# First attention: weighted sums as full-precision products over 32 columns, four heads in four column groups

## What was changed

`weigh` no longer multiplies whole groups. For each chunk of keys it issues four products, one for each head: 32 value columns of the context as it was loaded, times that head's 112 columns of probabilities, both as plain 32-bit floats in full precision, into 32 PSUM partitions of the head's own. The four heads of a group so go to four column groups of TensorE. The probabilities are copied to SBUF once, by ScalarE, in full; VectorE's subtraction for the low part is gone, and so are the high and low parts of the values (a copy on ScalarE and a subtraction on GpSimd for each batch). The result is one 128 x 112 tile, which ScalarE copies to `oT` in one instruction; VectorE's two copies are gone. The values are now read from the context buffer itself, until the end of a batch's last `weigh`; so there are three such buffers in place of two, loads of the context wait for that `weigh`, and the load of batch b + 2 stands behind the stores of keys and values in the queue. The first three chunks of phase B's weights, in place of two, go to these buffers ahead of phase B.

```diff
...
@@ -201,7 +202,7 @@
 
     with Memory(nc, "ab") as m:
         ab = {
-            "lead": m.sb("lead", [P, 2, KC * D]),
+            "lead": m.sb("lead", [P, CTX, KC * D]),
             "first": m.sb("first", [P, 2, DC, D], F32R),
             "stage": m.sb("stage", [P, STAGE_V + DC * TE]),
             "xres": m.sb("xres", [S, D]),
...
@@ -239,11 +241,10 @@
         x_mv = m.sb("x_mv", [S, 2])
         x_ve = m.sb("x_ve", [S, 1])
         x_rstd = m.sb("x_rstd", [S, 1])
-        v = [m.sb(f"v_{n}", [KP, 2, KC, D], F32R) for n in ("hi", "lo")]
         kT = [m.sb(f"kT_{n}", [P, 2, DC, TE], F32R) for n in ("hi", "lo")]
         qT = [m.sb(f"qT_{n}", [P, 2, G, S], F32R) for n in ("hi", "lo")]
         probs = m.sb("probs", [S, 2, 2, T])
-        pT = [m.sb(f"pT_{n}", [KP, 2, KC, HPG, S], F32R) for n in ("hi", "lo")]
+        pT = m.sb("pT", [KP, 2, KC, HPG, S])
         oT = m.sb("oT", [P, G, S])
         kn = m.sb("kn", [KP, D])
         squares = m.sb("squares", [KP, D])
...
@@ -316,11 +317,10 @@
         def _(sp):
             def load_ctx(b):
                 src = io["ctx"][b, :, :].rearrange("(c p) d -> p c d", p=KP)
-                if b >= 2:
-                    sp.wait_ge(v_split, b - 1)
-                    sp.wait_ge(kT_split, KC * (b - 2) + KC)
+                if b >= CTX:
+                    sp.wait_ge(out_ready, G * (b - CTX) + G)
                 for part in (slice(0, S), slice(S, KP)):
-                    sp.dma_start(ctx[part, b % 2, :, :], src[part, :, :]).then_inc(ctx_loaded[b % 2], 16)
+                    sp.dma_start(ctx[part, b % CTX, :, :], src[part, :, :]).then_inc(ctx_loaded[b % CTX], 16)
 
             def load_x(b):
                 if b:
@@ -384,19 +384,19 @@
             load_x(1)
             load_ug(0)
             load_ug(1)
+            load_ctx(2)
             sp.dma_start(signs[:, :], io["SU_ug"].rearrange("(a n) -> a n", a=1).broadcast_to([S, D])).then_inc(signs_loaded, 16)
             sp.wait_ge(w_split, 2)
             load_down(0)
 
             def load_lead(c):
 
-                sp.wait_ge(v_split, B - 1 + c)
-                sp.wait_ge(kT_split, KC * (B - 1 + c))
+                sp.wait_ge(out_ready, G * (B - CTX + c) + G)
                 for n in range(2):
                     sp.wait_ge(ug_stored[n], 16 * IC)
                 sp.wait_ge(down_stored, 16 * 13)
-                sp.dma_start(ab["lead"][:, c, 0:2 * D].rearrange("p (n d) -> p n d", n=2), io["wug"][c, :, :, :]).then_inc(lead_loaded, 16)
-                sp.dma_start(ab["lead"][:, c, 2 * D:3 * D], io["wdn"][c, :, :]).then_inc(lead_loaded, 16)
+                sp.dma_start(ab["lead"][:, (B + c) % CTX, 0:2 * D].rearrange("p (n d) -> p n d", n=2), io["wug"][c, :, :, :]).then_inc(lead_loaded, 16)
+                sp.dma_start(ab["lead"][:, (B + c) % CTX, 2 * D:3 * D], io["wdn"][c, :, :]).then_inc(lead_loaded, 16)
 
             def load_first():
                 sp.wait_ge(xr_stored, 32 * 5)
@@ -406,12 +406,12 @@
             for b in range(B + 1):
                 if b:
                     load_residual(b - 1)
-                if b + 2 < B:
-                    load_ctx(b + 2)
                 if b:
                     store_job(b - 1, 7)
                     store_values(b - 1, 2)
                     store_keys(b - 1)
+                if b and b + 2 < B:
+                    load_ctx(b + 2)
                 if b < B:
                     store_job(b, 1)
                     store_values(b, 0)
@@ -446,10 +446,6 @@
                 pool.wait_ge(x_shifted, b + 1)
                 pool.tensor_tensor(x_rstd[:, :], x_ve[:, :], keep["neghalf"][0:S, 0:1], ALU.pow).then_inc(x_scaled, 1)
 
-            def values_lo(b):
-                pool.wait_ge(v_hi, b + 1)
-                pool.tensor_tensor(v[1][:, b % 2, :, :], ctx[:, b % 2, :, :], f32(v[0][:, b % 2, :, :]), ALU.subtract).then_inc(v_split, 1)
-
             def key_norms(b, c):
                 t = KC * b + c + 1
                 pool.wait_ge(ssq_done, t)
...
@@ -527,10 +521,6 @@
                 act.wait_ge(ctx_turned, KC * b + c + 1)
                 src = shared[CTX_BANK[c]][:, 0:DC * KP].rearrange("p (c k) -> p c k", c=DC)
                 act.activation(kT[0][:, b % 2, :, c * KP:(c + 1) * KP], src, ACT.Copy).then_inc(kT_hi, 1)
-
-            def values_hi(b):
-                act.wait_ge(ctx_loaded[b % 2], 32 * (b // 2) + 32)
-                act.activation(v[0][:, b % 2, :, :], ctx[:, b % 2, :, :], ACT.Copy).then_inc(v_hi, 1)
 
             def query_hi(b):
                 act.wait_ge(q_turned, b + 1)
@@ -547,11 +537,11 @@
                                           accum_out=sums[:, b % 2, h:h + 1])
                 last.then_inc(probs_ready, 1)
 
-            def probs_hi(b, n):
+            def probs_copy(b, n):
                 act.wait_ge(turned_ready, PAIRS * b + n + 1 + 2)
                 g, half = n // 2, n % 2
-                act.activation(pT[0][:, g % 2, :, 2 * half:2 * half + 2, :].rearrange("p c j s -> p j c s"),
-                               turned[0:KP, :, 0:KC * S].rearrange("p j (c s) -> p j c s", c=KC), ACT.Copy).then_inc(pT_hi, 1)
+                act.activation(pT[:, g % 2, :, 2 * half:2 * half + 2, :].rearrange("p c j s -> p j c s"),
+                               turned[0:KP, :, 0:KC * S].rearrange("p j (c s) -> p j c s", c=KC), ACT.Copy).then_inc(pT_copied, 1)
 
             def square_keys(b, c):
                 t = KC * b + c
@@ -575,9 +565,7 @@
 
             def copy_out(b, g):
                 act.wait_ge(out_ready, G * b + g + 1)
-                for j in range(HPG // 2):
-                    last = act.activation(oT[rows(j), g, :], outp[rows(j), j * S:(j + 1) * S], ACT.Copy)
-                last.then_inc(out_copied, 1)
+                act.activation(oT[:, g, :], outp[:, 0:S], ACT.Copy).then_inc(out_copied, 1)
 
             def copy_job(b, n):
                 number, kind, u = job(b, n)
...
@@ -705,14 +689,6 @@
                 dve.wait_ge(masked, t)
                 dve.tensor_reduce(nmax[:, b % 2, 2 * n:2 * n + 2], score[0:S, :, 0:T], axis=AX.X, op=ALU.max, negate=True).then_inc(max_done, 1)
 
-            def probs_lo(b, n):
-                dve.wait_ge(pT_hi, PAIRS * b + n + 1)
-                g, half = n // 2, n % 2
-                heads = slice(2 * half, 2 * half + 2)
-                dve.tensor_tensor(pT[1][:, g % 2, :, heads, :].rearrange("p c j s -> p j c s"),
-                                  turned[0:KP, :, 0:KC * S].rearrange("p j (c s) -> p j c s", c=KC),
-                                  f32(pT[0][:, g % 2, :, heads, :]).rearrange("p c j s -> p j c s"), ALU.subtract).then_inc(pT_split, 1)
-
             def sum_keys(b, c):
                 dve.wait_ge(squared, KC * b + c + 1)
                 dve.tensor_reduce(ssq[:, :], squares[:, :].rearrange("p (g d) -> p g d", g=G), axis=AX.X, op=ALU.add).then_inc(ssq_done, 1)
@@ -722,12 +698,6 @@
                 dve.wait_ge(kt_turned, KC * b + c + 1)
                 dve.tensor_tensor(kn[:, :].rearrange("p (g d) -> p g d", g=G), shared[0][0:KP, :].rearrange("p (g d) -> p g d", g=G),
                                   rk[:, :].unsqueeze(2).broadcast_to([KP, G, P]), ALU.mult).then_inc(kn_done, 1)
-
-            def copy_out(b, g):
-                dve.wait_ge(out_ready, G * b + g + 1)
-                for j in range(HPG // 2, HPG):
-                    last = dve.tensor_copy(oT[rows(j), g, :], outp[rows(j), j * S:(j + 1) * S])
-                last.then_inc(out_copied_too, 1)
 
             def reciprocals(b):
                 dve.wait_ge(probs_ready, PAIRS * b + PAIRS + 1)
...
@@ -909,29 +872,25 @@
             def turn_probs(b, n):
                 t = PAIRS * b + n
                 pe.wait_ge(probs_ready, t + 1 + 1)
-                pe.wait_ge(pT_split, t + 1)
+                pe.wait_ge(pT_copied, t + 1)
                 for i in range(2):
                     for c in range(KC):
                         last = pe.transpose(turned[0:KP, i, c * S:(c + 1) * S], probs[:, n % 2, i, c * KP:(c + 1) * KP], ident[0:S, 0:S])
                 last.then_inc(turned_ready, 1)
 
             def weigh(b, g):
-                pe.wait_ge(pT_split, PAIRS * b + 2 * g + 2 + 1)
+                pe.wait_ge(pT_copied, PAIRS * b + 2 * g + 2 + 1)
                 pe.wait_ge(out_copied, G * b + g + 1)
-                pe.wait_ge(out_copied_too, G * b + g + 1)
                 pe.wait_ge(job_copied, G * b + g + 1)
-                if g == 0:
-                    pe.wait_ge(v_split, b + 1)
-                for n, (s, r) in enumerate(PASSES):
-                    for c in range(KC):
-                        last = pe.matmul(outp[:, 0:HPG * S], v[s][:, b % 2, c, g * P:(g + 1) * P],
-                                         pT[r][:, g % 2, c, :, :].rearrange("p j s -> p (j s)"),
-                                         start=n == 0 and c == 0, stop=n == len(PASSES) - 1 and c == KC - 1)
+                for c in range(KC):
+                    for j in range(HPG):
```

(46 more changed lines are left out.)

3 lines of the change are left out of this document (removed).

## The computation

```python
def _mha(q, k, v):                       # q: normalized x; k and v: both the context
    qh = q.reshape(B, Sq, HEADS, hd).transpose(0, 2, 1, 3)
    kh = k.reshape(B, Sk, HEADS, hd).transpose(0, 2, 1, 3)
    vh = v.reshape(B, Sk, HEADS, hd).transpose(0, 2, 1, 3)
    scores = jnp.einsum('bhqd,bhkd->bhqk', qh, kh) / math.sqrt(hd)
    ...
    attn = jax.nn.softmax(scores, axis=-1)
    out = jnp.einsum('bhqk,bhkd->bhqd', attn, vh)
    return out.transpose(0, 2, 1, 3).reshape(B, Sq, D)

x = x + jnp.tanh(g_xattn[0]) * _L0_xattn_ref(_layernorm(x, axis=-1), ctx_2048, ctx_2048)
```

## Baseline

| | before |
|---|---|
| median of 3 runs | 2349.1 us (2346.99 to 2350.01) |
| profiled execution | 2350.4 us |
| its span | 2348.7 us |
| TensorE busy in the span | 2196.4 us, 94% |
| TensorE weight loads | 1828.4 us, 78% |
| VectorE busy | 1434.5 us, 61% |
| ScalarE busy | 1250.7 us, 53% |
| GpSimd busy | 743.7 us, 32% |
| mean granted TensorE clock | 0.97 of full speed |

### Profiler output for the unedited kernel

The page is one execution under the profiler, slowest core; times in us unless marked ns, Lnnn a source line. Parts: engine busy times, 40 slices in busy tenths (PEclk is TensorE's granted clock), DMA queues, the critical chain, the costliest instruction groups (busy, mean ns, idle before and its releaser), DMA issues. The chain is left out here.

```text
span 2348.7 us, 36734 instructions
## 1 busy us (share of the span) xinstructions
PE 2196.4 (94%) x11992; PEld 1828.4 (78%) x11992; DVE 1434.5 (61%) x2711; ACT 1250.7 (53%) x3160; POOL 743.7 (32%) x828
## 2 busy tenths in 40 slices
PE   6999999999998999999987996999999997798998
PEld 4777777777776888888876884888888886686887
DVE  5666666767664434455445554777777774424897
ACT  4666666666664333344323433766677763213785
POOL 2442543543442000000002442555555554002352
PEclk9999999999999999999998998999999999898899
DMA  4423333443324601010004334232222221100111
GB/s 140 126 87 117 110 119 114 139 126 109 105 77 109 253 1 54 1 63 28 1 18 138 117 110 137 97 100 99 91 95 83 78 99 52 57 16 27 32 45 42
DMA packets 161346, 200.41 MB, mean 85 GB/s; under 512 B 63280, under 2 KB 101168, under 8 KB 160720
## 3 DMA queue, kind: packets, MB, share of 16 engines
q1 hardware_dynamic: 161232, 198.91, 26.5%
HBM read 124.99 MB, written 73.89 MB: 85 GB/s over the span
## 5 line engine op out<-in xcount | busy, mean ns | idle before, releaser
L1671 POOL TENSOR_TENSOR c_probs<-c_probs,c_rsum 112x375 f32<-112x375 f32 x256 | 213.1, 835 | 231.2 <-DVE c_rsum L1781 225.4
L1777 DVE TENSOR_REDUCE c_nmax<-c_score 112x1 f32<-112x375 f32 x256 | 136.2, 533 | 97.4 <-PE c_score L1847 97.4
L1227 DVE SCALAR_TENSOR_TENSOR b_hidden<-b_up,b_ug_scale,b_silu 128x512 f32<-128x512 f32 (+1 forms) x64 | 43.7, 683 | 213.0 <-ACT b_silu L1198 213.0
L1198 ACT ACTIVATE b_silu<-b_gate,b_ug_scale 128x512 f32<-128x512 f32 (+1 forms) x64 | 40.7, 636 | 249.9 <-PE b_up L1272 249.8
L1725 ACT ACTIVATE c_pT_hi<-c_turned 125x336 fp32r<-125x336 f32 x256 | 115.6, 452 | 108.0 <-PE c_turned L1855 108.0
L546 ACT ACTIVATE a_probs<-a_score,a_nmax 112x375 f32<-112x375 f32 x256 | 144.9, 577 | 50.1 <-DVE a_nmax L706 48.8
L553 ACT ACTIVATE a_pT_hi<-a_turned 125x672 fp32r<-125x672 f32 x128 | 94.1, 735 | 134.6 <-PE a_turned L915 134.6
L1396 POOL TENSOR_TENSOR q_x_ve<-q_x_mv,keep_ln_eps 128x1 f32<-128x1 f32 x14 | 2.7, 191 | 487.7 <-DVE q_x_mv L1473 487.7
L1718 ACT ACTIVATE c_probs<-c_score,c_nmax 112x375 f32<-112x375 f32 x256 | 148.2, 579 | 0.0
L884 PE MATMUL a_shared<-a_w_lo,a_kT_hi 128*125 128x512 f32 x384 | 134.6, 432 | 0.0
L1855 PEld LDWEIGHTS c_turned<-keep_ident,c_probs 112*125 112x125 f32 x768 | 121.7, 189 | 15.9 <-POOL c_probs L1671 7.0
(11 more groups left out here) (289 smaller groups left out, 6357.8 us busy)
## 6 DMA issues: line engine op xcount, KB each, us to landing
q<-q_qT SPq DMA_DIRECT2D x14, 1024.0 KB
c_q_raw<-q SPq DMA_DIRECT2D x16, 896.0 KB
k<-ab_stage SPq DMA_DIRECT2D x16, 752.0 KB, 4.9
c_k_raw<-k SPq DMA_DIRECT2D x16, 752.0 KB
v<-ab_stage SPq DMA_DIRECT2D x48, 250.0 KB
c_v_raw<-v SPq DMA_DIRECT2D x16, 750.0 KB
ab_lead<-in_ctx_dram SPq DMA_DIRECT2D x16, 672.0 KB
wug<-a_ug_turned SPq DMA_DIRECT2D x32, 256.0 KB, 3.8
```

What stands on the lines that cost most here:

```text
L1671: pool.tensor_tensor(probs[:, h % AHEAD, :], probs[:, h % AHEAD, :], rsum[:, p, h:h + 1].broadcast_to([S, T]), ALU.mult).then_inc(scaled, 1)
L1777: dve.tensor_reduce(nmax[:, p, h:h + 1], score[h % AHEAD][0:S, 0:T], axis=AX.X, op=ALU.max, negate=True).then_inc(max_done, 1)
```

## Forecast, written ahead of the run

TensorE was taken to bound phase A; from 2349 us, shorter sums save 67 us, the chain of a pair gives 12 us back and the start saves 1 us, giving 2293 us, range 2268 to 2325.

## Timing with the edit

Run time went down by 3.0%.

| | before | after |
|---|---|---|
| median | 2349.2 us (4 runs, 2346.99 to 2350.01) | 2279.4 us (4 runs, 2274.13 to 2281.86) |
| ratio to before | | 0.9701, 95% interval 0.9683 to 0.972 |
| span of the profiled execution | 2348.7 us | 2280.1 us |
| first matmul of phase B's gates starts at | 758.5 us | 689.6 us |
| last scores of the fourth block start at | 2323.8 us | 2255.1 us |

A forecast was written before the change was run, and what follows sets the result against it.

The forecast's parts named there:

- TensorE is the bound in phase A: Phase A, 30 to 660 us: TensorE busy 607 of 630 us, VectorE 430 and ScalarE 399, so a weighted sum's TensorE cost counts.
- the groups overlap less than fourfold: Weighted sums in phase A: four column groups overlap, 0.8 to 0.9 us a sum from 1.91, saving 67 us over 64.
- The work taken from VectorE, ScalarE and GpSimd was off the path: Phase A: relieving these engines pays only in shorter queues; the forecast counts 1 us, perhaps saved at the start.
- The chain of a pair: Phase A: scores, mask and maximum, exponentials, turn, copy; mostly not shortened, so TensorE waits for it, taking 12 us off the gain.
- The sum: Whole kernel: 2349 - 67 + 12 - 1, about 2293 us, with phases B to D unchanged.
- The strongest other way: Phase A sums: column groups do not overlap, each sum takes 2.2 us, kernel about 2369 us; chance of slower 0.10.

## Review

### Why the prediction was right about the total, and wrong about one part of it

The main cause of the gain is that TensorE, which is the bound of phase A, needs 0.71 us for a weighted sum in place of 1.91 us, because four small full-precision products run in four column groups at the same time. With the sums in one column group and nothing else altered, a sum took 2.42 us and the kernel 2364.8 us, slower than the 2349 us from which it came. The work that the change takes from the other engines is a second cause, nearly as large: from the changed kernel, going back to the wide products alone costs 45 us, and putting the other engines' work back alone costs 38 us.

- **TensorE is the bound in phase A.** Right. It is busy 611 of 630 us after, as it was 607 of 630 us before, and all of the gain lies ahead of phase B, which starts 68.9 us earlier.
- **A full-precision product of 112 columns costs 0.19 us of streaming, and the groups overlap less than fourfold, so that a sum takes 0.8 to 0.9 us.** The mechanism was right, the size was off: 0.71 us, 3.4 times less than the 2.42 us in one group, and 1.28 us with two groups. The 64 sums are 77 us shorter, not 67 us. One figure that led to it was worked out wrongly: by the column, six products of the scores come to 1.07 us and not 0.95 us, so they overlap more than was said (1.07 to 0.70 us). On the Trainium skill's page "TensorE: Matmul & The Clock Gate", section "Measured speedup vs the span model", three column tiles of 32 columns, with 512 columns streamed, are given as 2.38 times as fast; the 1.9 times for two groups and 3.4 times for four measured here lie on either side of it.
- **The work taken from VectorE, ScalarE and GpSimd was off the path and is worth about 1 us.** This is the step that failed. With the wide products kept at 1.90 us a sum and the other engines relieved, the kernel took 2324.0 us, 24 us less than before. With the short sums and all the other engines' work put back it took 2317.7 us, 38 us more than the changed kernel. I had taken low totals of busy time (VectorE 430, ScalarE 399 of 630 us) for slack, but an order of instructions has no slack where a long one stands ahead of a short one that TensorE needs. One such place was shown by a run: the 1.48 us copy for the high part of the values stood ahead of the copy of a job, and the next sum waited for that one, 10.1 us of waiting between 30 and 670 us before the change and none after it. With this copy and GpSimd's subtraction put back alone, 10.9 us of the same wait returned and the kernel took 2293.8 us.
- **The chain of a pair takes 12 us back.** Right in kind, too large: TensorE's waits for the exponentials rose from 1.1 to 7.6 us. With the 0.39 us mask taken out of each pair they fell back to 1.6 us; the kernel took 2264.9 us, 14.5 us less, but not by the chain alone, as waits for the keys and for GpSimd fell with them. What else came back I had not foreseen: going over to the small products costs 0.16 us at each sum, 10 us.
- **The sum.** I had -67 + 12 - 1 = -56 us and the kernel gained 70 us. In the trace of phase A: sums -77, the wait for the copied job -10, entry to the small products +10, waits for the exponentials +7; that is -70 us, against 68.9 us measured, and the other waits and the clock make up the rest. Both terms of gain were larger than I had them, and the entry cost took part of that off, so that the time stayed in the range. That the terms beside the sums came so near (11 us back forecast, 8 us measured) is luck: too much for the chain, nothing for the entry and too little for the relief cancelled.
- **The strongest other way, no overlap and 2369 us.** It did not come. The run with one column group took 2364.8 us, near the price, but in part by luck: a sum took 2.42 us and not 2.2 us, which with the entry cost makes 43 us over the kernel before, and the relief of the other engines took more than half of that back.

The two halves do not simply add. From the kernel before, the short sums alone (with all other work put back) gain 31.5 us, the relief alone 24 us, and both together 70 us. The trace accounts for what the relief is worth with short sums: with all the work back, TensorE waits 24 us more between 30 and 670 us, and its granted clock is 0.97 instead of 0.99 in the mean, worth some 13 us. Put back one at a time the parts cost 14 us (values), 2 us (copies) and -7 us (VectorE's subtraction), so most of the 38 us belongs to none of them alone: it lies in where the engines' orders meet. By the traces most of the 29 us between the 9 us of the parts and the 38 us of the whole comes from one meeting: VectorE's subtraction delays a GpSimd add by 1.1 us, the copies of the sums delay VectorE's normalization by 0.37 us, and with both back the two fall together, the normalization takes 2.7 us in place of 0.54 us, and TensorE waits 2.2 us for the keys behind it in each of eight batches. A run with only these two back was not made.

The changed kernel also has a third context buffer and later loads of the context. All the experiments keep them, so they were not tried by themselves; in no list of TensorE's waits between 30 and 670 us does a load of the context stand, before or after.

### What to carry to other kernels

Where one engine is the bound, count what its work costs first, and look for places in which it wastes its array: here the wide product made four blocks for every one that was used, in three passes, and four small products side by side did the same in 37% of the time. Then go through the orders of the other engines for long instructions that stand ahead of what the bound engine waits for; their share of busy time doesn't tell. Try the parts of such a relief together as well as one at a time: here they came to 9 us one at a time and to 38 us together. And the shorter the bound engine's work gets, the less of the next saving comes through: with relieved engines, of 109 us that sums in one group cost over four, 85 us showed; of the 36 us that two groups cost over four, only 19 us did.

### What the runs showed of the hardware

- **Column groups.** 24 matmuls of 32 x 112 in full precision took 2.42 us in one column group, 1.28 us in two and 0.71 us in four. The turn in front of them took 0.84 us until they began, in one group as in four, against 0.68 us in front of the 128-column products of the one-pass type.
- **VectorE beside GpSimd.** VectorE's normalization (112 x 512, from SBUF to SBUF) took 0.54 us by itself and 2.01 us where it started 0.63 us after GpSimd's 2.36 us add had begun; it ended 0.28 us after the add. The Trainium skill's page "SBUF — State Buffer", section "Who interferes with whom", has such operations of VectorE and GpSimd share a port pair that whoever issues first keeps for the whole instruction. The traces agree where the two are well apart: with VectorE's instruction starting 0.45 us ahead of the add, it took 0.54 us. Where it is recorded only 0.09 us ahead (the kernel with all the work put back), it took 2.71 us all the same, so recorded starts this close do not tell who goes first. This is a good part of why a kernel with 0.85 us more work for each pair on VectorE was 7 us faster: its add came 1.1 us later and the normalization got through ahead of it.
- **A wait can cost more than itself.** In the changed kernel the 1.17 us wait for the keys is followed, in two of eight batches, by a stretch at the lower clock; behind the other six there is none. TensorE's timeline in one of them:

```profile
410.76 0.97 PE L869 MATMUL a_shared<-keep_ident,a_kn 125*128 125x125 f32 x4 [1.17 <-DVE a_kn L699]
411.39 2.05 PE L847 MATMUL a_shared<-a_w_hi,a_kT_hi 128*125 128x512 f32 x4
413.24 1.05 PE L847 MATMUL a_shared<-a_w_lo,a_kT_hi 128*125 128x512 f32 x2
```

  Four matmuls of 512 columns take 1.85 us there (411.39 to 413.24), where the same four take 1.03 us elsewhere (300.55 to 301.58). In the other of the two batches the granted clock of the stretch behind the wait is 0.60 in the mean, third number from the end:

```profile
206.80:210.20 3.40, 3.40 (x14) 2.65 (x13) 1.15 (x2) 2.32 (x7) 0.00 (x0) 0.60 0.30 102
```

  So 1.2 GHz was granted for most of it, in place of 2.4 GHz. With all the split work back, such a stretch stands behind six of the eight waits of 2.2 us, and the mean clock was 0.97.
